# Layer 0 attention: softmax sums as four rows, laid over the partitions by DMA and inverted there

**Trace summary.** How to read it: one execution, slowest core, us unless ns; L and a number is a source line. 1 busy time by engine, 2 the same in 40 slices (tenths; PEclk the granted TensorE clock), 3 DMA queues, 4 the chain that set the end, 5 groups by cost and what they waited for, 6 DMA issues and landing times. The chain is left out here.

```text
span 2280.6 us, 30505 instructions
## 1 busy us (share of the span) xinstructions
PE 1798.1 (79%) x9076; PEld 887.0 (39%) x9090; DVE 1653.5 (73%) x3703; ACT 987.9 (43%) x1947; POOL 762.7 (33%) x659
## 2 busy tenths in 40 slices
PE   4799999996556997669979947996756888739996
PEld 2344444443342335213344422335412233437775
DVE  3576777775556883489944867863568999779998
ACT  1334444442423663239841013761255766335552
POOL 2455555552130221300010131221015666434443
PEclk8899999997777997779998977996867998759998
DMA  4343443330004110331100032100010000020000
GB/s 126 92 94 88 97 93 89 92 79 12 17 9 142 44 37 2 115 94 38 37 3 0 0 114 75 46 23 5 17 40 17 0 0 0 11 83 1 0 0 19
DMA packets 98010, 105.64 MB, mean 46 GB/s; under 512 B 27650, under 2 KB 72196, under 8 KB 97252
## 3 DMA queue, kind: packets, MB, share of 16 engines
q1 hardware_dynamic: 97892, 104.18, 16.9%
HBM read 36.49 MB, written 19.92 MB: 25 GB/s over the span
## 5 line engine op out<-in xcount | busy, mean ns | idle before, releaser
L2214 ACT ACTIVATE l0a_core_probs<-bank 128x512 f32<-128x512 f32 x256 | 151.9, 598 | 185.0 <-PE bank L2128 177.5
L538 PE MATMUL bank<-stg_k_st,stg_q_st 48*128 48x512 bf16 (+3 forms) x768 | 172.0, 349 | 51.4 <-PEq L266 46.4
L2037 DVE TENSOR_REDUCE l0a_core_rowmax<-bank 128x1 f32<-128x512 f32 x256 | 169.3, 667 | 47.0 <-PE bank L2015 46.5
L1503 POOL TENSOR_TENSOR l3scan_hc<-l3scan_state,l3scan_c_sb 128x512 f32<-128x512 f32 x128 | 162.1, 1269 | 82.3 <-DVE l3scan_state L1485 73.0
L554 PE MATMUL bank<-stg_q_st,stg_k_st 64*128 64x512 bf16 (+3 forms) x768 | 165.6, 334 | 24.5 <-ACT l1a_core_probs L610 8.2
L1443 PE MATMUL bank<-l3scan_hc,ident 128*128 128x512 f32 x256 | 153.2, 689 | 30.1 <-DVE l3m_zs L1495 21.0
L591 DVE TENSOR_REDUCE l1f_core_rowmax<-bank 128x1 f32<-128x512 f32 x256 | 154.3, 671 | 10.0 <-PE bank L538 10.0
L2015 PE MATMUL bank<-l0a_core_k_hi,l0a_core_q_split 128*128 128x512 f32 x256 | 127.7, 508 | 42.2 <-DMA l0a_core_q_split<-l0a_core_q_rest 29.8
L610 ACT ACTIVATE l1f_core_probs<-bank 128x512 f32<-128x512 f32 x256 | 138.0, 602 | 44.3 <-PE bank L554 41.0
L1485 DVE TENSOR_TENSOR_SCAN l3scan_state<-l3scan_decay,bank 128x512 f32<-128x512 f32 x128 | 154.1, 1209 | 1.5 <-ACT l3scan_decay L1465 1.5
L1765 POOL TENSOR_TENSOR l3e_hid_lo<-l3e_hid,l3e_hid_hi 128x512 fp32r<-128x512 f32 x72 | 100.8, 1401 | 136.4 <-DVE l3e_hid_hi L1756 136.4
(11 more groups left out here) (495 smaller groups left out, 4078.1 us busy)
## 6 DMA issues: line engine op xcount, KB each, us to landing
l0a_core_q_t<-l0a_core_q_t SPq DMA_DIRECT2D x128, 64.0 KB, 2.0
l0a_core_q_split<-l0a_core_q_hi SPq DMA_DIRECT2D x64, 128.0 KB, 2.3
l0a_core_q_max<-l0a_core_q_hi SPq DMA_DIRECT2D x64, 128.0 KB, 2.3
l0a_core_q_split<-l0a_core_q_rest SPq DMA_DIRECT2D x64, 128.0 KB, 2.3
l3g_w<-in_l3f_w SPq DMA_DIRECT2D x18, 256.0 KB, 5.9
l0a_core_k_t<-l0a_core_k_t SPq DMA_DIRECT2D x64, 64.0 KB, 2.0
l0a_core_k_lo<-l0a_core_k_rest SPq DMA_DIRECT2D x32, 128.0 KB, 2.3
stg_q_st<-l1a_q_scr SPq DMA_DIRECT2D x32, 96.0 KB, 2.5
```

Of the source, the lines that this page charges most:

```text
L538: nc.tensor.matmul(bank_of["m", n][:, 0:keys_to(qt)], q_st[g][half(r), j, qt * P:(qt + 1) * P], k_st[g][half(r), j, 0:keys_to(qt)], start= ...
L1503: nc.gpsimd.tensor_tensor(hc[n % HC_RING][:, :], state[n % RING][:, :], c_sb[n % RING][:, :], ALU.mult).then_inc(hc_done, 1)
L2037: ins = nc.vector.tensor_reduce(rowmax[p % 2][:, s:s + 1], src[:, :], AX.X, ALU.max)
L2214: nc.scalar.activation(probs[p % 2][:, kt, h, :], e_bank[(p + s + (s >= SUM_AT)) % 2][:, :], ACT.Exp, scale=scale).then_inc(exp_done, 1)
```

**Old kernel.**

| what | before |
|---|---|
| median of 3 runs | 2286.45 us (2284.67 to 2291.96) |
| the profiled execution: its time, its span | 2282.32 us, 2280.6 us |
| TensorE, VectorE, ScalarE, GpSimd busy, whole span | 1798.1, 1653.5, 987.9, 762.7 us |
| TensorE, VectorE, ScalarE, GpSimd busy in 114 to 513 us, inside the stage | 375.6, 290.5, 163.3, 223.8 us |
| reciprocals (L2182), 128x128, 128 of them | 119.1 us, 936 ns each |
| waits of the SyncE queue in 114 to 513 us: turn (L2265), q swap (L2273), low part (L2093) | 60.1, 48.6, 38.7 us |
| wait of TensorE in 114 to 513 us for the low part's DMA | 20.2 us, 12 times |

**Computes.**

```python
q = (x @ Wq).reshape(B, L, H, DH)      # B, L, H, DH = 4, 512, 16, 64
k = (x @ Wk).reshape(B, L, KV, DH)     # KV = 4
v = (x @ Wv).reshape(B, L, KV, DH)
q = q * cos + _rotate_half(q) * sin
k = k * cos + _rotate_half(k) * sin
qg = q.reshape(B, L, KV, G, DH)
attn = jnp.einsum('bqkgd,bskd->bkgqs', qg, k) * scale
attn = jax.nn.softmax(attn, axis=-1)
out = jnp.einsum('bkgqs,bskd->bqkgd', attn, v).reshape(B, L, H * DH)
return out @ Wo
```

**Patch.** The four matmuls with ones now write 32 partitions each and none adds to another: they fill the four quarters of the bank with four partial sums, two for each head. ScalarE copies the bank to `sums`. Four DMAs take one row of each quarter and lay its 512 numbers over 128 partitions, four to a partition. VectorE adds the two parts of each head and takes the reciprocal of eight numbers a partition. One DMA stores them to DRAM, and two read them back, each spread over 64 partitions. On SyncE the four packing DMAs stand behind the maxima, the store behind the high parts, and the two spreading DMAs behind the low parts. The division moves from step 0 to step 2 of its unit, the projection from step 3 to step 4.

```diff
@@ -1880,13 +1882,18 @@
+            sums = [sc.sb(f"sums{i}", [P, SEQ]) for i in range(2)]
+            packed = [sc.sb(f"packed{i}", [P, SUM_ROWS, TPS]) for i in range(2)]
+            packed_inv = [sc.sb(f"packed_inv{i}", [P, 2, TPS]) for i in range(2)]
+            inv_scr = [sc.scratch(f"inv_scr{i}", [2, SEQ], F32) for i in range(2)]
-            ones = sc.sb("ones", [P, A_DH])
+            ones = sc.sb("ones", [P, SUM_TILE])
+            sums_packed, inv_stored, inv_spread = ([sc.sem(f"{n}{i}") for i in range(2)] for n in ("sums_packed", "inv_stored", "inv_spread"))
...
@@ -2144,10 +2150,9 @@
                 b, p = at(*unit, 1)
                 wait_unit(pe, summed, unit, 1, 1)
                 pe.wait_ge(exp_done, A_STEPS * (number(unit) + 1) + later)
-                for h in range(2):
-                    nc.tensor.matmul(e_bank[(p + SUM_AT) % 2][half[h], :], ones[:, :], total[unit[1] % 2][:, h, :], start=True, stop=False)
-                for h in range(2):
-                    mm = nc.tensor.matmul(e_bank[(p + SUM_AT) % 2][half[h], :], ones[:, :], probs[unit[1] % 2][:, TPS - 1, h, :], start=False, stop=True)
+                for j in range(SUM_ROWS):
+                    src = total[unit[1] % 2][:, j // 2, :] if j % 2 == 0 else probs[unit[1] % 2][:, TPS - 1, j // 2, :]
+                    mm = nc.tensor.matmul(e_bank[(p + SUM_AT) % 2][SUM_TILE * j:SUM_TILE * (j + 1), :], ones[:, :], src, start=True, stop=True)
                 mm.then_inc(s_ready, 1)
 
             def pe_y(pe, unit):
...
@@ -2163,7 +2168,7 @@
             def pe_unit(pe, b, p):
                 for s in range(A_STEPS):
                     pe_e(pe, b, p, s)
-                    if s == SUM_AT and is_real(at(b, p, -2)):
+                    if s == SUM_AT + 1 and is_real(at(b, p, -2)):
                         pe_y(pe, at(b, p, -2))
                     if s == SUM_AT - 1 and is_real(at(b, p, -1)):
                         pe_v(pe, at(b, p, -1), TPS - 2)
...
@@ -2176,14 +2181,20 @@
                         if step_of(use) == s:
                             pe_use(pe, n, use, since=i)
 
-            def dve_invert(dve, unit, i):
-                cols, piece = slice(i * SEQ // PIECES, (i + 1) * SEQ // PIECES), inv[unit[1] % 2]
-                dve.wait_ge(s_kept, number(unit) + 1)
-                nc.vector.reciprocal(piece[:, cols], piece[:, cols]).then_inc(inverted, 1)
+            def slot_rounds(unit):
+
+                return PAIRS // 2 * unit[0] + unit[1] // 2 + 1
+
+            def dve_invert(dve, unit):
+                i = unit[1] % 2
+                dve.wait_ge(sums_packed[i], 16 * SUM_ROWS * slot_rounds(unit))
+                nc.vector.tensor_tensor(packed_inv[i][:, :, :], packed[i][:, 0:SUM_ROWS:2, :], packed[i][:, 1:SUM_ROWS:2, :], ALU.add).then_inc(added, 1)
+                dve.wait_ge(added, number(unit) + 1)
+                nc.vector.reciprocal(packed_inv[i][:, :, :], packed_inv[i][:, :, :]).then_inc(inverted, 1)
 
             def dve_norm(dve, unit):
                 b, p = unit
-                dve.wait_ge(inverted, PIECES * (number(unit) + 1))
+                dve.wait_ge(inv_spread[p % 2], 32 * slot_rounds(unit))
                 wait_unit(dve, y_step, at(b, p, -2), 1, 1)
                 dve.wait_ge(pv_done, TPS * (number(unit) + 1))
                 nc.vector.tensor_tensor(o_n[p % 2][:, :], o_bank[p % 2][:, :], inv[p % 2][:, :], ALU.mult).then_inc(normed, 1)
...
@@ -2191,14 +2202,13 @@
             def dve_unit(dve, b, p):
                 last, listed = at(b, p, -1), numbered(b, p)
                 for s in range(A_STEPS):
+                    if s == 2 and is_real(at(b, p, -2)):
+                        dve_norm(dve, at(b, p, -2))
                     for n, use in listed:
                         if step_of(use) == s:
                             dve_use(dve, n, use)
-
-                    if 3 <= s < 3 + PIECES and is_real(last):
-                        dve_invert(dve, last, s - 3)
-                    if s == 0 and is_real(at(b, p, -2)):
-                        dve_norm(dve, at(b, p, -2))
+                    if s == 5 and is_real(last):
+                        dve_invert(dve, last)
 
             def act_unit(act, b, p):
                 rope = at(b, p, 3)
...
@@ -2224,8 +2234,9 @@
             def act_sum(act, unit):
                 p = unit[1]
                 act.wait_ge(s_ready, number(unit) + 1)
-                wait_unit(act, normed, at(*unit, -2), 1, 1)
-                nc.scalar.copy(inv[p % 2][:, :], e_bank[(p + 1 + SUM_AT) % 2][:, :]).then_inc(s_kept, 1)
+                if is_real(at(*unit, -2)):
+                    act.wait_ge(sums_packed[p % 2], 16 * SUM_ROWS * slot_rounds(at(*unit, -2)))
+                nc.scalar.copy(sums[p % 2][:, :], e_bank[(p + 1 + SUM_AT) % 2][:, :]).then_inc(s_kept, 1)
 
             def act_keep(act, b):
                 act.wait_ge(y_step, PAIRS * (b + 1))
...
@@ -2273,18 +2284,43 @@
                     sp.dma_start(swapped[SWAP * i:SWAP * (i + 1), :], turned[SWAP * (i ^ 1):SWAP * (i ^ 1) + SWAP, :]).then_inc(
                         q_swapped if what == "q" else k_swapped, 16)
 
+            def sp_pack(sp, unit):
+                i = unit[1] % 2
+                sp.wait_ge(s_kept, number(unit) + 1)
+                for j in range(SUM_ROWS):
+                    sp.dma_start(packed[i][:, j, :], sums[i][SUM_TILE * j:SUM_TILE * j + 1, :].rearrange("o (c t) -> o c t", t=TPS)).then_inc(
+                        sums_packed[i], 16)
+
+            def sp_store(sp, unit):
+                i = unit[1] % 2
+                sp.wait_ge(inverted, number(unit) + 1)
+                sp.dma_start(inv_scr[i].rearrange("h (c t) -> c h t", t=TPS), packed_inv[i][:, :, :]).then_inc(inv_stored[i], 16)
+
+            def sp_spread(sp, unit):
+                i = unit[1] % 2
+                sp.wait_ge(inv_stored[i], 16 * slot_rounds(unit))
+                for h in range(2):
+                    sp.dma_start(inv[i][half[h], :], inv_scr[i][h:h + 1, :].to_broadcast([A_DH, SEQ])).then_inc(inv_spread[i], 16)
+
             def sp_unit(sp, b, p):
-                turn, rope = at(b, p, 1), at(b, p, 3)
+                turn, rope, last = at(b, p, 1), at(b, p, 3), at(b, p, -1)
                 if is_real(rope):
                     for what in "qk" if keyed(rope) else "q":
                         sp_swap(sp, rope, numbered(b, p), what)
                 if is_real(turn):
                     sp_maxima(sp, use_of(numbered(b, p), "turn", 0), turn)
+                if is_real(last):
+                    sp_pack(sp, last)
                 if is_real(rope):
                     sp_place_high(sp, rope)
+                if is_real(last):
+                    sp_store(sp, last)
+                if is_real(rope):
                     sp_place_low(sp, rope)
-                    if keyed(rope):
-                        sp_place_keys(sp, rope)
+                if is_real(last):
+                    sp_spread(sp, last)
+                if is_real(rope) and keyed(rope):
+                    sp_place_keys(sp, rope)
                 if is_real(rope) and keyed(rope):
                     sp_values(sp, rope)
 
...
@@ -2314,6 +2350,9 @@
                     sp_values(sp, (0, 2))
                     sp_maxima(sp, use_of(numbered_before, "turn", 0), (0, 0))
                     run(sp, sp_unit)
+                    sp_pack(sp, END)
+                    sp_store(sp, END)
+                    sp_spread(sp, END)
 
                 @block.tensor
                 def _(pe):
...
@@ -2333,8 +2372,7 @@
                         dve_use(dve, n, use)
                     run(dve, dve_unit)
                     dve_norm(dve, at(*END, -1))
-                    for i in range(PIECES):
-                        dve_invert(dve, END, i)
+                    dve_invert(dve, END)
                     dve_norm(dve, END)
 
                 @block.scalar
```

More of the change, by code:

```diff
@@ L1840 @@
 SWAP = 32
+SUM_TILE = 32
+SUM_ROWS = P // SUM_TILE
 PER_SEQ = PAIRS // 2 * (WITH_KEYS + WITHOUT_KEYS)
@@ L1882, in attention64 @@
             total = [sc.sb(f"total{i}", [P, 2, SEQ]) for i in range(2)]
+            sums = [sc.sb(f"sums{i}", [P, SEQ]) for i in range(2)]
+            packed = [sc.sb(f"packed{i}", [P, SUM_ROWS, TPS]) for i in range(2)]
+            packed_inv = [sc.sb(f"packed_inv{i}", [P, 2, TPS]) for i in range(2)]
             inv = [sc.sb(f"inv{i}", [P, SEQ]) for i in range(2)]
+            inv_scr = [sc.scratch(f"inv_scr{i}", [2, SEQ], F32) for i in range(2)]
             o_n = [sc.sb(f"o_n{i}", [P, SEQ]) for i in range(2)]
-            ones = sc.sb("ones", [P, A_DH])
+            ones = sc.sb("ones", [P, SUM_TILE])
             names = ("loaded v_ready v_kept set put taken q_added q_high q_low k_added k_high k_low e_ready exp_done pv_done "
-                     "pool_step summed s_ready s_kept inverted normed y_step y_kept q_swapped k_swapped")
+                     "pool_step summed s_ready s_kept added inverted normed y_step y_kept q_swapped k_swapped")
```

(4 more changed lines are left out.)

**After the run.** The kernel now needs 3.6% more time.

The changed kernel took 2369.26 us (median of 4 runs, 2362.92 to 2380.87), against 2288.03 us for the kernel before on the same chips. The ratio is 1.036, with a 95% interval of 1.0311 to 1.0409. It is 81 us slower, where 34 us were forecast (2320 us). The measured time lies above the stated range, which ended at 2362 us.

What follows compares the result with a forecast made beforehand. The prediction took SyncE's queue, not TensorE, to set the pace: issues at 0.66 us each plus 0.8 us for the store made 1.04 us more a unit, 33 us over 32 units, giving 2320 us, range 2286 to 2362 us.

Steps and rivals of the forecast that it cites:

- the direction: Whole kernel: slower by over 0.3%, chance 0.80; within 0.3%, 0.07; faster by over 0.3%, 0.13.
- SyncE's queue would set the pace: Layer 0 attention: the one queue that issues everything, not TensorE, sets the pace once seven DMAs a unit are added.
- the sum for the queue: SyncE in layer 0 attention: keyed unit 17.9 us, other 13.3 us; a pair 31.2 against 29.1, 33 us over 32 units.
- The wait for the store: SyncE before the spreading reads: some 2.0 us to land, 1.2 us covered by the two low parts, 0.8 us left.
- TensorE's 0.86 us a unit: Layer 0 attention: two rounds of the sum's matmuls, started 0.86 us apart, become one, saving about that a unit.
- VectorE's relief: VectorE loses four reciprocals of 936 ns, gains two tiny operations; only part shortens TensorE's waits for shared banks.
- its case for a faster kernel: Packing DMAs fit queue gaps, three units of lead absorb later swaps, TensorE's saving comes through: about 2262 us; faster, chance 0.13.

**Why the prediction was wrong.**

**The main cause.** The seven DMAs that the change adds a unit are issued by SyncE, which issues everything else in this stage too, in order, at about 0.6 us each. With the seven issued by SyncE and nothing waiting for them, the kernel took 2342 us; without them 2293 us; with the same seven issued by ScalarE, their two largest cut to one partition, 2295 us; and with that cut on SyncE 2344 us. So about 50 of the 81 us are SyncE's time for issuing. Some 25 us more come with the waits for their landing: the complete kernel took 2369 us. Some 5 to 7 us are lost even without any of the DMAs.

**What was right is the direction, and that SyncE's queue would set the pace.** The forecast was 2320 us, with at most 2362, and the time lies above that. What failed is the sum for the queue.

**The step that failed: waits of the queue that were put at nothing.** The prediction laid the issues of two units end to end, 0.66 us for each, added 0.8 us a unit for the store's landing, and got 15.6 us a unit, 1.04 us more than before. So it took it that the new issues would fill all of the queue's other waits. A unit took 16.93 us from copy to copy of the sums, 2.37 us more than before. SyncE's waits in the 456 us from 114 to 570 us of the changed kernel, some 27 units (in all, times, longest):

```profile
SPq L2276 <- DVE l0a_core_rowmax L2043: 37.6, 25, 3.0
SPq L2284 <- DVE l0a_core_k_t L2040: 20.9, 13, 2.8
SPq L2303 <- DMA l0a_core_inv_scr<-l0a_core_packed_inv: 19.3, 19, 1.4
SPq L2297 <- DVE l0a_core_packed_inv L2193: 11.8, 12, 1.6
```

The wait for the store is 0.7 us a unit, as forecast. But SyncE also waits 1.4 us a unit for the maxima, 0.8 us for the rotated keys and 0.4 us for the inverse, 2.6 us that the sum had at nothing. The issuing itself took less than forecast, 13.6 us a unit (what the waits leave of 16.93 us) against 14.9. So the missed waits were hidden in part by issues that were priced too high. The 1.33 us a unit between 15.6 and 16.93 us are 41 of the 48 us by which the time was missed.

The queue had waits to fill: 5.6 us a unit in the kernel before. Most of the new issuing did go into them, but not all. With nothing waiting for the seven DMAs, a unit took 16.44 us against 14.96 without them, 1.48 us more for some 4.4 us of issuing. SyncE waits for the rotated and split parts, which come from a swap (the DMAs that exchange halves for the rotation) that it has issued at the head of the same unit, or for the transpose of the maxima, which comes only after earlier low parts (the second half of the split queries, laid into place by DMA) have landed. With the seven ahead of the low parts it waited for the maxima, with the seven behind them for the high and the low part, and both orders took the same time (2342.2 and 2342.9 us).

**Second missed term: the drain.** The prediction counted the waits for landing only where they lie in the steady order of the queue, and put what happens at the end of the stage at nothing. At the end there is no other work behind which the round trips could hide. The last three divisions of the changed kernel (timeline of VectorE; in brackets the idle time before and what ended it):

```profile
596.23 0.69 DVE L2200 TENSOR_TENSOR l0a_core_o_n<-bank,l0a_core_inv 128x512 f32<-128x512 f32 x1 [5.39 <-DMA l0a_core_inv<-l0a_core_inv_scr]
...
607.28 0.69 DVE L2200 TENSOR_TENSOR l0a_core_o_n<-bank,l0a_core_inv 128x512 f32<-128x512 f32 x1 [5.38 <-DMA l0a_core_inv<-l0a_core_inv_scr]
...
623.14 0.69 DVE L2200 TENSOR_TENSOR l0a_core_o_n<-bank,l0a_core_inv 128x512 f32<-128x512 f32 x1 [6.18 <-DMA l0a_core_inv<-l0a_core_inv_scr]
```

From the last copy of the sums (612.0) to the last division (623.1) there are 11.1 us: pack, land, invert, store, land, spread, land. In the kernel before these were 4.0 us (542.0 to 546.0). The difference is 7 of the 48 us. Between the last transpose of maxima and the last division, the complete kernel takes 38.3 us (584.8 to 623.1), the one in which nothing waits for the DMAs 21.7 us (578.5 to 600.2) and the kernel before 25.6 us (520.4 to 546.0). So 16.6 of the 21 us by which the profiled executions of the first two differ arise there.

**Third missed step: what the change saves.** The prediction said that TensorE's 0.86 us a unit and VectorE's relief alone were worth 28 to 37 us, and its case for a faster kernel rested on that (its 2320 us did not, as that sum went by the queue alone). Both savings are worth nothing. With the seven DMAs left out the changed kernel took 2292.7 us, and the kernel before with only one round of sums left out 2291.9 us, 6.7 and 5.8 us slower than the kernel before beside them (2286.0). TensorE was busy for 94% of the stage and still did not bound it alone: in one unit of each pair, the one after the unit that also prepares a key head, it already waited for the low parts, 20.2 us in 12 waits, which grew to 29.0 us without the seven DMAs. A shorter TensorE waits longer there, and after the longer wait its clock falls. In the 57 us slices of the run without the DMAs the granted clock is 0.93 to 0.95 against 1.00 before. An estimate from that: 0.06 of a 57 us slice is 3.4 us lost to the clock, and the 3.9 units in a slice had saved 3.4 us. That the wait grew and the clock fell is shown in both runs; how much each would give back without the other was not tried apart.

**What else was right.** The four narrow matmuls of the sums do run as one round. Before, two rounds of four matmul records started 0.86 us apart at the full clock. Now the records come in two groups of four, one for each quarter of the bank, and within a group all start within 0.02 us. VectorE's reciprocals went from four of 936 ns to one of 203 ns, and in the steady part nobody had waited for them. The later division and projection cost little: in the steady part VectorE waits 5.9 us in all for the spread inverses (114 to 570 us).

**What to carry to other kernels.**

Before moving work to DMAs, count the issues of the engine that will issue them, and add its waits, since an engine that issues in order can use a wait only if what stands next is ready: here some 4.4 us of new issues a unit met 5.7 us of waits, and 1.5 us of them still came on top. Nor can the queue be taken as full: 3.4 us of waits a unit were left in it. An engine that is busy for 94% may still be waiting once in each turn of a loop for someone else; leave its saved work out in a trial run (here one line) before building anything on it. And a chain of three DMAs that hides in the steady state is paid in full where the pipeline drains.

**What was not expected of the hardware.**

- Less work made TensorE's matmuls slower. A wait of 1.52 us in the kernel before was followed by matmuls at the full clock. After 2.25 us without the seven DMAs, and 2.40 us in the kernel before with one round of sums left out, windows of 4.4 and 4.5 us had 0.64 and 0.63 granted, and eight matmuls took 3.47 and 3.52 instead of 1.94 us. The fall came some 1.4 us after the end of these waits, not at it. The length of the wait alone does not decide: in the kernel before the clock fell after a wait of 2.12 us and not after one of 2.33 us.
- The same seven DMAs hurt in different ways from different queues: from SyncE by 49.5 us of issuing, with the low parts landing in 2.3 us (median) as before; from ScalarE by 27 us that went away when their two large pieces were cut to one partition, with the low parts landing in 2.6 us (median).
- A tiny VectorE operation isn't always tiny: the addition of 8 numbers a partition takes 167 ns at the least, 856 ns in the median and 2381 ns at most. GpSimd goes with it: 30 of the 32 additions started while GpSimd was at work on one of its additions or subtractions, and each of them ended within 0.04 us of the end of that one (in one case 280.91 us against 280.89 us). The two that started while GpSimd was idle took 167 ns. VectorE's reciprocals behind them, on the same 8 numbers, took 202 to 206 ns each time.
